# Softmax normalisation of a decoder layer: exponentials scaled on POOL ahead of the product with V, O copied by ScalarE

## The diff under test

POOL multiplies the exponentials of a group in place by the reciprocals of their sums, in eight instructions (four heads, top rows of 128 columns and bottom rows of 256), and the transposes wait for these. This stands in POOL's queue between the two accumulating DMAs of a step, or, in steps whose second half has a norm (steps 6, 9, 10, 13 and 14), at the step's end behind that norm. The transposes of the reciprocals, their copy by ScalarE and their PSUM and SBUF space are gone. ScalarE copies O from PSUM in two instructions per group, in place of VectorE's two multiplications. VectorE inverts the sums earlier in a step. In POOL's prologue the negation of A and the first group's scaling stand ahead of the work on the rest of x.

```diff
--- before.py
+++ after.py
@@ -97,7 +97,6 @@
         kv_sb = sb("kv_sb", [P, 3, 2 * S])
         e_sb = sb("e_sb", [P, 2, QPG, 3 * P])
         pt_sb = sb("pt_sb", [P, 2, 3 * P])
-        rz_sb = sb("rz_sb", [P, 2, QPG * S])
         o_sb = sb("o_sb", [P, QPG, S])
         negmax = sb("negmax", [P, 2, 2 * QPG])
         esum = sb("esum", [P, 2, 2 * QPG])
@@ -166,7 +165,6 @@
         w_ps, t_ps, pt_ps, o_ps, proj_ps = bank("w_ps"), bank("t_ps"), bank("pt_ps"), bank("o_ps"), bank("proj_ps")
         s_top = s_ps[:, 0, :].rearrange("p (h t) -> p h t", h=QPG)
         s_bot = [s_ps[:, 1 + n, :].rearrange("p (h t) -> p h t", h=2) for n in range(2)]
-        rz_ps = s_ps[:, 1:3, :].rearrange("p c n -> p (c n)")
         in_ps = [pt_ps, t_ps, o_ps, proj_ps]
 
         last_ps = {"gT": w_ps, "x2T": (pt_ps, proj_ps), "up": (s_ps[:, 0, :], s_ps[:, 1, :]), "logits": o_ps,
@@ -197,7 +195,7 @@
         first_full, first_free = sem("first_full"), sem("first_free")
         w_full, w_free = sem("w_full"), sem("w_free")
         scores_ready, max_done, exp_done = sem("scores_ready"), sem("max_done"), sem("exp_done")
-        rsum_done, rz_ready, rz_out = sem("rsum_done"), sem("rz_ready"), sem("rz_out")
+        rsum_done, e_scaled = sem("rsum_done"), sem("e_scaled")
         pt_ready, pt_out, pv_done, o_done = sem("pt_ready"), sem("pt_out"), sem("pv_done"), sem("o_done")
         proj_done, proj_added = sem("proj_done"), sem("proj_added")
 
@@ -374,8 +372,6 @@
                 m.then_inc(scores_ready, 1)
 
             def scores_bottom(i, pair):
-                if i and pair == 0:
-                    pe.wait_ge(rz_out, i)
                 o = s_bot[pair]
                 pe.matmul(o[:, :, P:S], ident_b[:], mask_b[:].unsqueeze(1).broadcast_to((P, 2, P)),
                           start=True, stop=False, skip_group_check=True)
@@ -387,7 +383,7 @@
 
             def transposes(i, h):
                 k = QPG * i + h
-                pe.wait_ge(exp_done, k + 1)
+                pe.wait_ge(e_scaled, 2 * k + 2)
                 if k:
                     pe.wait_ge(pt_out, k)
                 else:
@@ -408,12 +404,6 @@
                 pe.matmul(o, kv_sb[:, i % 3, S:S + D], p_t[:, 0:S], start=True, stop=False, skip_group_check=True)
                 pe.matmul(o[:, P:S], kv_sb[:, i % 3, S + D:S + 2 * D], p_t[:, S:S + P], start=False, stop=True,
                           skip_group_check=True).then_inc(pv_done, 1)
-
-            def inverse_sums(i):
-                pe.wait_ge(rsum_done, i + 1)
-                for k in range(2 * QPG):
-                    m = pe.transpose(rz_ps[:, k * P:(k + 1) * P], rsum[:, i % 2, k:k + 1].broadcast_to((P, P)), ident[:])
-                m.then_inc(rz_ready, 1)
 
             def project(i, pair):
                 b, g = divmod(i, NKV)
@@ -564,8 +554,6 @@
                     qkv_unit(s + 1, 2)
                 if j >= 0:
                     transposes(j, 3)
-                if i < NG:
-                    inverse_sums(i)
                 phases(tail_at(PE_TAIL, s, "b"))
                 if j >= 0:
                     pv(j, 2)
@@ -663,11 +651,12 @@
                     act.wait_ge(pv_done, k - 1)
                 act.activation(pt_sb[:, h % 2, :], pt_ps[:, 0:3 * P], ACT.Copy).then_inc(pt_out, 1)
 
-            def rz_copy(i):
-                act.wait_ge(rz_ready, i + 1)
-                if i >= 2:
-                    act.wait_ge(o_done, 2 * (i - 1))
-                act.activation(rz_sb[:, i % 2, :], rz_ps, ACT.Copy).then_inc(rz_out, 1)
+            def copy_out(i, pair):
+                act.wait_ge(pv_done, QPG * i + 2 * pair + 2)
+                if i:
+                    act.wait_ge(proj_done, 2 * (i - 1) + pair + 1)
+                act.activation(o_sb[:, 2 * pair:2 * pair + 2, :].rearrange("p h s -> p (h s)"), o_ps,
+                               ACT.Copy).then_inc(o_done, 1)
 
             def scan_decay(t):
                 b, m = divmod(t, TPB)
@@ -818,6 +807,8 @@
                 if s == 1:
                     scan_decay(0)
                     scan_decay(1)
+                if j >= 0:
+                    copy_out(j, 0)
                 if s > 1 and 2 * s < TILES:
                     scan_decay(2 * s)
                 phases(tail_at(ACT_TAIL, s, "a"))
@@ -832,9 +823,9 @@
                     kv_copy(s + 1)
                 if j >= 0:
                     pt_copy(j, 3)
-                if i < NG:
-                    rz_copy(i)
                 phases(tail_at(ACT_TAIL, s, "b"))
+                if j >= 0:
+                    copy_out(j, 1)
 
             two = slice(2 * LB, 2 * B)
             act.preload_act_table(ACT.Silu)
@@ -890,14 +881,6 @@
             def invert_sums(i):
                 dve.wait_ge(exp_done, QPG * (i + 1))
                 dve.reciprocal(rsum[:, i % 2, :], esum[:, i % 2, :]).then_inc(rsum_done, 1)
-
-            def normalise_out(i, pair):
-                dve.wait_ge(pv_done, QPG * i + 2 * pair + 2)
-                dve.wait_ge(rz_out, i + 1)
-                if i:
-                    dve.wait_ge(proj_done, 2 * (i - 1) + pair + 1)
-                dve.tensor_tensor(o_sb[:, 2 * pair:2 * pair + 2, :].rearrange("p h s -> p (h s)"), o_ps,
-                                  rz_sb[:, i % 2, pair * 512:(pair + 1) * 512], ALU.mult).then_inc(o_done, 1)
 
             def four(ap):
                 return ap.rearrange("p (n j l) -> p n j l", n=2, j=DT)
@@ -1090,6 +1073,8 @@
                 if s > 1:
                     scan(t0)
                     times_c(t0)
+                if i < NG:
+                    invert_sums(i)
                 phases(tail_at(DVE_TAIL, s, "a"))
                 if s == 4:
                     for op in range(3):
@@ -1097,10 +1082,6 @@
                     small_of(1)
                 if s > 1:
                     drive_in(t1)
-                if j >= 0:
-                    normalise_out(j, 0)
-                if i < NG:
-                    invert_sums(i)
                 if s == 5:
                     softplus(1)
                     dt_u(1)
@@ -1108,14 +1089,11 @@
                     drive_in(t0)
                     scan(t0)
                     times_c(t0)
-                    normalise_out(j, 1)
                     drive_in(t1)
                 if s:
                     scan(t1)
                     times_c(t1)
                 phases(tail_at(DVE_TAIL, s, "b"))
-                if j >= 1:
-                    normalise_out(j, 1)
 
             two = slice(2 * LB, 2 * B)
             flat = res2.rearrange("p a n -> p (a n)")
@@ -1190,6 +1168,14 @@
                 y = y_sb[:, b % 2, :, :, :].rearrange("p n j l -> p (n j l)")
                 pool.dma_start(y, h_st[:, t % 2, :], accum_op=ALU.add).then_inc(acc_done, 16)
 
+            def scale_rows(i):
+                pool.wait_ge(rsum_done, i + 1)
+                for h in range(QPG):
+                    for n, cols in enumerate((slice(0, P), slice(P, 3 * P))):
+                        e = e_sb[:, i % 2, h, cols]
+                        pool.tensor_scalar(e, e, rsum[:, i % 2, 2 * h + n:2 * h + n + 1], 1.0, ALU.mult,
+                                           ALU.mult).then_inc(e_scaled, 1)
+
             def norm_scale(n, b):
                 two = slice(2 * b, 2 * b + 2)
                 pool.wait_ge(mv_done[n], 2 * b + 2)
@@ -1211,10 +1197,11 @@
                     pool.wait_ge(q01_loaded, 16)
                     pool.wait_ge(wq_loaded[0], 16)
                 wq_high(g)
+            pool.wait_ge(a_exp, 1)
+            pool.tensor_scalar(a_mat[:], a_mat[:], -1.0, 1.0, ALU.mult, ALU.mult).then_inc(a_done, 1)
+            scale_rows(0)
             pool.wait_ge(x_rest_loaded, 16)
             pool.tensor_scalar(xT_hi[:, :, S:], xT_f[:, :, S:], 1.0, 1.0, ALU.mult, ALU.mult).then_inc(x_rest_hi, 1)
-            pool.wait_ge(a_exp, 1)
-            pool.tensor_scalar(a_mat[:], a_mat[:], -1.0, 1.0, ALU.mult, ALU.mult).then_inc(a_done, 1)
             pool.wait_ge(x_rest_hi, 1)
             for k in range(KT):
                 pool.tensor_tensor(xT_lo[:, k, S:], xT_f[:, k, S:], xT_hi[:, k, S:], ALU.subtract).then_inc(x_rest_lo, 1)
@@ -1232,9 +1219,14 @@
                 if s:
                     accumulate(2 * s - 2)
                 phases(tail_at(POOL_TAIL, s, "a"))
+                late = tail_at(POOL_TAIL, s, "b")
+                if 0 < s < NG and not late:
+                    scale_rows(s)
                 if s:
                     accumulate(2 * s - 1)
-                phases(tail_at(POOL_TAIL, s, "b"))
+                phases(late)
+                if 0 < s < NG and late:
+                    scale_rows(s)
             norm_scale(0, LB)
             norm_scale(2, LB - 1)
             norm_scale(1, LB)
```

## The computation

```python
def _L0_attn_ref(x, weight_qkv, weight_proj):
    NH, NKV, D = (16, 4, 128)
    QPG = NH // NKV
    ...
    scores = jnp.einsum('bsgqd,btgd->bgqst', q, k) * scale
    causal = jnp.tril(jnp.ones((s, s), dtype=bool))
    scores = jnp.where(causal, scores, jnp.finfo(scores.dtype).min)
    attn = jax.nn.softmax(scores, axis=-1)
    out = jnp.einsum('bgqst,btgd->bsgqd', attn, v)
    out = out.reshape(b, s, NH * D)
    return jnp.einsum('bse,he->bsh', out, weight_proj)

x = _layernorm(x + _L0_attn_ref(x, L0_attn_weight_qkv, L0_attn_weight_proj), axis=-1)
x = _layernorm(x + _L0_xattn_ref(ctx_1024, x, ...), axis=-1)
x = _layernorm(x + _L0_ffn_ref(x, ...), axis=-1)
```

## The kernel as it stood

| | |
|---|---|
| median of three runs | 338.9 us (338.29 to 341.34) |
| profiled execution | 340.79 us, span 338.9 us |
| mean granted clock of TensorE | 0.968 |
| TensorE matmuls | 299.9 us busy, 88% |
| TensorE weight loads | 257.3 us, 76% |
| VectorE (DVE) | 267.4 us, 79% |
| ScalarE (ACT) | 223.4 us, 66% |
| GpSimd (POOL) | 72.6 us, 21% |

### Its profile

How to read it: one execution, slowest core, us unless ns; L and a number is a source line. 1 busy time by engine, 2 the same in 40 slices (tenths; PEclk the granted TensorE clock), 3 DMA queues, 4 the chain that set the end, 5 groups by cost and what they waited for, 6 DMA issues and landing times.

```text
span 338.9 us, 5509 instructions
## 1 busy us (share of the span) xinstructions
PE 299.9 (88%) x1978; PEld 257.3 (76%) x1978; DVE 267.4 (79%) x336; ACT 223.4 (66%) x587; POOL 72.6 (21%) x99
## 2 busy tenths in 40 slices
PE   4997778999979979999999899999998998994392
PEld 3656557788868959998988789998987896883281
DVE  0494999978698999986849999868499989886313
ACT  2588966977957768786657886867479878531400
POOL 1374051101010331311012512100005221112301
PEclk9999999999999979999999999999999999999559
DMA  7969206685545133846550609393705284533100
GB/s 251 358 230 287 85 0 190 151 198 124 127 93 155 63 92 65 219 84 166 102 148 3 182 15 224 52 235 58 196 3 147 41 189 108 109 62 62 34 0 31
DMA packets 17723, 41.86 MB, mean 123 GB/s; under 512 B 3224, under 2 KB 8864, under 8 KB 17696
## 3 DMA queue, kind: packets, MB, share of 16 engines
q0 software_dynamic: 4032, 14.68, 24.1%
q1 hardware_dynamic: 13664, 26.82, 24.1%
HBM read 25.64 MB, written 1.18 MB: 79 GB/s over the span
## 4 chain that ended last, share of the span: by engine, by line
PE 50%; DVE 9%; ACT 5%; POOL 4%; issue 3%; POOLq 0%; DVEq 0%; ACTq 0%
PE proj_ps L428 10%; PE o_ps L408 5%; PE s_ps L384 4%; PE pt_ps L396 3%; PE s_ps L372 3%; PE w_ps L309 3%; PE w_ps L308 3%; PE w_ps L307 3%; PE o_ps L409 3%; PE s_ps L415 2%; DVE wqkv_f L919 2%; DVE wqkv_f L911 2%; PE t_ps L494 2%; PE t_ps L476 2%; ACT L720 1%
## 5 line engine op out<-in xcount | busy, mean ns | idle before, releaser
L919 DVE TENSOR_TENSOR_SCAN wqkv_f<-wqkv_f 128x1024 f32<-128x1024 f32 x32 | 72.5, 2265 | 0.3
L428 PE MATMUL proj_ps<-wp_f,o_sb 128*128 128x256 f32 x256 | 60.8, 380 | 1.2 <-DVE o_sb L899 1.2
L1191 POOL DMA_DIRECT2D y_sb<-wqkv_f x28 | 24.5, 876 | 170.5 <-DVE wqkv_f L928 135.3
L685 ACT ACTIVATE wqkv_f<-dt,a_mat 128x255 f32<-128x255 f32 x128 | 54.1, 501 | 5.7 <-DVE wqkv_f L1089 2.9
L428 PEld LDWEIGHTS proj_ps<-wp_f,o_sb 128*128 128x128 f32 x256 | 46.2, 190 | 6.8 <-DVE o_sb L899 1.7
L650 ACT ACTIVATE e_sb<-s_ps,negmax 128x128 f32<-128x128 f32 x64 | 22.6, 365 | 32.7 <-DVE negmax L888 32.7
L408 PE MATMUL o_ps<-pt_sb,kv_sb 128*128 128x256 f32 x128 | 38.9, 386 | 4.7 <-ACT pt_sb L664 4.7
L307 PE MATMUL w_ps<-xT_hi,wqkv_hi 128*128 128x256 f16 x150 | 41.0, 273 | 0.4 <-ACT q_sb L633 0.3
L309 PE MATMUL w_ps<-xT_hi,wqkv_lo 128*128 128x256 f16 x150 | 40.9, 273 | 0.0
L308 PE MATMUL w_ps<-xT_lo,wqkv_hi 128*128 128x256 f16 x150 | 40.9, 273 | 0.0
L899 DVE TENSOR_TENSOR o_sb<-o_ps,rz_sb 128x512 f32<-128x512 f32 x32 | 22.0, 689 | 22.9 <-PE o_ps L409 22.6
(11 more groups left out here) (171 smaller groups left out, 559.5 us busy)
## 6 DMA issues: line engine op xcount, KB each, us to landing
y_sb<-wqkv_f POOLq DMA_DIRECT2D x28, 512.0 KB, 6.0
b_row<-bc_rows SPq DMA_DIRECT2D x16, 512.0 KB, 5.8
c_row<-bc_rows SPq DMA_DIRECT2D x16, 512.0 KB, 4.3
wp_f<-in_wpT SPq DMA_DIRECT2D x1, 2048.0 KB, 12.9
wqkv_f<-in_wqkvT SPq DMA_DIRECT2D x1, 1536.0 KB, 7.4
resid<-in_x SPq DMA_DIRECT2D x1, 1024.0 KB, 5.2
wqkv_f<-in_wqkvT SPq DMA_DIRECT2D x1, 768.0 KB, 7.2
xT_f<-in_xT SPq DMA_DIRECT2D x1, 768.0 KB, 14.2
```

Source lines behind the costliest of these rows:

```text
L428: m = pe.matmul(proj_ps[:, a * HID:(a + 1) * HID], o_sb[:, h, a * P:(a + 1) * P], wp_f[:, g * QPG + h, :], start=g == h == a == 0, stop=g ...
L685: e = act.activation(decay[:, t % 2, at + 1:at + S], dt[:, j, b * S + 1:(b + 1) * S], ACT.Exp, scale=a_mat[:, j, 2 * m + n:2 * m + n + 1])
L919: dve.tensor_tensor_scan(h_st[:, t % 2, :], decay[:, t % 2, :], drive[:, t % 2, :], 0.0, ALU.mult, ALU.add).then_inc(scan_done, 1)
```

## Expected

The prediction took TensorE as the bound in the middle of the kernel. From 338.9 us it took 13 off for the removal and added 6 for the scaling and 1 for ScalarE's copies: 333 us, 326 to 340 in 8 cases of 10.

## On the chip

The edit cost 4.0% of the run time.

The changed kernel takes 352.75 us (median of five runs, 352.5 to 354.48), against 340.51 us before in runs beside it (338.29 to 341.34). The ratio is 1.0396, with a 95% interval of 1.0355 to 1.0437: slower by 4%. The profiled execution has a span of 352.7 us and a mean granted clock of 0.93, where it was 0.968.

A forecast was written before the change was run, and what follows sets the result against it.

The forecast's parts named there:

- Spreading removed, worth 13 us: TensorE, mid-kernel: dropping eight spreading transposes per group and the waits for reciprocals was to win about 13 us.
- twelve steps that were to give 0.9 us each: Steps outside the prologue and the gate's table loads: TensorE's removed weight loads were to save 10.9 us together.
- three steps with the gate's table loads: There TensorE waits for ScalarE's copy of the last transposes, so shorter work was to give nothing, only longer waiting.
- 3.9 us of waits for the reciprocals: TensorE's removed waits, 3.9 us in total; perhaps 2 us of them were to be won on top.
- POOL's scaling, at most 5.1 us a group: POOL's added work: at most 1.3 us per head of 384 columns, 5.1 us per group, estimated from 1.71 us for 128x512.
- The scaling's cost, 6 us: Five steps with a late norm: scaling behind it stalls transposes there and in the next step; 1.2 us each charged.
- ScalarE's copies, 1 us: At each step's end ScalarE waits for the last product before copying, which may cost 1 us over the kernel.
- The way to the other side: POOL takes twice the estimate, ScalarE's wait delays exponentials: late steps lose 3 us, others 1, about 342 us; slower by over 1%: 0.13.

## Review

### Why the prediction missed

The forecast was 333 us, a gain; the kernel took 352.75, a loss of 4%. The main cause is that POOL is held up while VectorE works on operands in SBUF, and the change both gave POOL much more to do and took away the gap in which a norm got through. Two numbers show it. Without POOL's scaling the kernel took 343.93 us: of 13.4 us lost (by the ratio to before, as all differences here), 7.7 come with the scaling. With three useless copies from PSUM added on VectorE, where the multiplication of O had stood, it took 346.65 us, 6.2 us less. The three steps with these copies, in which the first norm of a sequence runs beside VectorE's products and scans, were shorter by 6.0 us together; the rest of the steps changed too (one lost 7.2 us, another and the end won 8.4), so the two numbers overlap and are not to be added.

The forecast's sum was 13 us won, 6 lost to the scaling and 1 to ScalarE's copies. Measured one after another, it was 3.2 won by the removal alone, 8.9 lost when ScalarE copies O in place of VectorE, and 7.7 lost when POOL scales too. In the other order the scaling costs 15.4 us and the copies 1.2.

- **Spreading removed, worth 13 us: the first step that failed.** With the transposes and their copy gone, the scaling left out and O copied by VectorE, the kernel took 335.37 us, 3.2 us (1.8 to 4.7) less than before. Of the twelve steps that were to give 0.9 us each (10.8 us, not 10.9), five gave 0.8 to 0.9, two 0.6 and one 1.7, but one gave nothing and two grew, step 1 by 1.7 us; that the three steps with the gate's table loads give nothing was right. Of the 3.9 us of waits for the reciprocals nothing was gained there, as TensorE then waited 3.6 us for the next thing in VectorE's queue. Here a wait for an engine that is late ended with that engine, not with the instruction it is booked on.
- **POOL's scaling, at most 5.1 us a group.** It averaged 6.9 us (111.1 us for 16 groups), ranged from 3.2 us, where VectorE was idle, to 11.4, and was over 5.1 in 13 groups. The single row it rested on (1.71 us for 128x512) was itself the mean of durations from 0.69 to 3.71 us; the spread was the warning.
- **The scaling's cost, 6 us, all in the steps with a late norm and those after them.** TensorE's waits booked on the scaling sum to 6.1 us, near the 6 forecast, but that is luck: 4.06 of them lie in one step, step 7, and 1.38 stand at a place where TensorE waits 1.37 us without any scaling. Step 7 took 22.0 us against 16.6 without the wait: the 4.06 us themselves, and 3.4 us at a granted clock of 0.50 behind them. And with the scaling written to an unread tile, so that TensorE waited for none of it, the kernel still took 349.28 us, 4.2 us more than without it. That cost was put at nothing: POOL's queue also holds norms and accumulating DMAs. At the end the last DMAs were issued behind 11.4 us of scaling, and TensorE's one long wait for VectorE there grew from 5.2 to 7.8 us; but the stretch from step 15 to the end, 61.0 us before and 64.2 after, took 63.0 without any scaling, so only 1.2 us of its growth come with it.
- **ScalarE's copies, 1 us: the other step that failed by far.** Copies of O on ScalarE, together with a VectorE that has no PSUM operation at that place any more, cost 8.9 us (343.93 against 335.37 us). The forecast looked at ScalarE's idle time and did not ask what stands beside what on VectorE and POOL once the multiplication is gone. By the lengths of the steps 6.1 of it lie in steps 5, 9 and 13, where the first norm of a sequence runs. In steps 9 and 13 its second instruction, of 128x2 elements, took 2.23 us beside a scan, 0.19 before the change and 0.19 again with the useless copy beside it, and TensorE's waits of 4.03 us fell to 2.33, as many as with VectorE's copies. So there the cost is VectorE's order and not ScalarE's waiting. For the rest it stays open: ScalarE's copies beside a VectorE that keeps a PSUM operation there, without the scaling, were not run.
- **The way to the other side**, POOL at twice the estimate, 342 us, named the right engine; it took 1.4 times the estimate. It left out the norms, the end and the clock.

What stays open: how the 7.7 us split between direct waits, the queue behind the scaling and the end; how much of them would go if POOL scaled at its undisturbed 3.2 us a group, since no run does that; and why with ScalarE's copies step 1 is 4.8 us longer (20.6 to 25.4 us), of which step 2 gives 3.3 back, and step 4 3.0 us shorter. With the scaling moved ahead of the norms the kernel took 350.95 us, 1.5 less, with intervals that overlap: step 7 fell by 3.6 us, but TensorE then waited 1.7 us there for ScalarE, which waited for the norm. So its place in the queue is not the main part.

### What to carry to other kernels

POOL is not free because it is idle: count what VectorE does at that time on SBUF, and look at the spread of a like POOL instruction's durations and at its longest, not at the mean alone. Before an instruction is taken off one engine, look at what runs on the other engines beside it; one that reads PSUM may be the gap in which another engine gets its turn. And the gain of shorter work on a busy engine is bounded by how long every other wait of that step stays hidden; a kernel with only the removal done would have shown 3 us to pay the new work with.

### What the runs showed of the hardware

POOL's scalings in the changed kernel from 199 to 203 us, where VectorE was idle or nearly so (minimum, median, maximum in ns):

```profile
L1176 POOL TENSOR_SCALAR e_sb<-e_sb,rsum x8: 367/422/475, 199.5 to 202.2; 128x128 f32<-128x128 f32 x4, 128x256 f32<-128x256 f32 x4
```

They took 0.37 to 0.48 us each there, and about 2.5 us beside a scan (up to 3.76 in the trace, where one overlaps the one before it). VectorE was slowed little: its product from two SBUF operands went from 1219 to 1278 ns on average, the scan from 2265 to 2310. So the delay was not shared evenly. A POOL instruction of 128x2 that began 0.05 us behind a scan's start took 2.23 us and ended within 0.02 us of the scan's end; beside the copy or the multiplication that reads PSUM it took 0.19 us. The Trainium skill, SBUF — State Buffer, section "Who interferes with whom", states that a VectorE instruction with two SBUF inputs contends with a POOL instruction that reads SBUF, that one with at most one SBUF input (outside the two-port modes) does not, and that the port pair they share is an exclusive lock; this case's traces agree, 2.23 against 0.19 us.

TensorE ran on at half its clock after waits of 4.03 and 4.06 us in the middle of the kernel: the granted clock was 0.50 from 198.7 to 204.2 us and from 146.2 to 149.6. Eight weight loads of the scores took 2.04 us at 200.18 where they took 1.08 in step 10 before, which followed a wait of 1.46 us at full clock. The length of the wait alone does not tell: in the kernel without scaling and with O copied by VectorE, one of 3.28 us was followed by full clock, one of 2.33 us by a granted clock of 0.50 for 3.4 us. The mean granted clock of the kernel fell from 0.968 to 0.93 with the change. The Trainium skill, TensorE: Matmul & The Clock Gate, section "What's actually happening", says that the clock is 1.2 or 2.4 GHz according to how busy TensorE has been, and the spacings of weight loads, 0.21 us in step 7 of the changed kernel and 0.11 before, fit these two.
